# Stores and rotations on ScalarE's queue, ids loaded in quarters, and ScalarE's operations at other places

### What is the reference?

```python
e = stack([tbl_f[ids[:, f]] for f in range(39)], axis=1)      # (2048, 39, 16)
x0, xk = e, e
for idx, (W, b) in enumerate(params):                         # W: (39, fields of xk, 128)
    z = einsum('bhd,bkd,hks->bsd', x0, xk, W) + b[None, :, None]
    z = relu(z)
    if idx != 2:
        xk = z[:, :64, :]
        direct.append(z[:, 64:, :])
    else:
        direct.append(z)
logit = sum(concatenate(direct, axis=1), axis=-1)             # (2048, 256)
h = relu(concatenate([logit, dense_ctx], axis=1) @ W_top1 + b_top1)
h = relu(h @ W_top2 + b_top2)
y = h @ W_top3
```

### What does the change do?

Seven things change together: (1) `store_rows` and `rotations` are issued by ScalarE, the stores directly behind the stack copy at item 18 and the rotations at item 23, while SyncE keeps the replications, the ids and the logits; (2) transposes and stack copy come four items earlier (13 and 18 instead of 17 and 22); (3) the third layer's relu (`RELU2_PLACE`) comes at item 1 of the head of layer 2 instead of 5, and the other relus and lane sums move by one or two items; (4) in the middle of a chunk the three T items come at 0, 1 and 3 instead of 0, 2 and 4; (5) VectorE makes the rest of a V item three items after its product instead of four (`LAG`); (6) ids are loaded in four quarters with a semaphore for each, and each quarter is asked for before the chunk that gathers it; (7) where q is 2, GpSimd's gathers begin one G item later (`GATHER_PLACE`). In the first chunks the gathers follow the quarters too.

```diff
--- before.py
+++ after.py
@@ -54,17 +54,18 @@
 PRODS = 8
 HIS = 6
 LOS = 4
-SPREAD_PLACE = 5
-TRANSPOSE_PLACE = 17
-STACK_PLACE = 22
-DIRECT1_PLACE = 0
-RELU2_PLACE = 5
+SPREAD_PLACE = 6
+TRANSPOSE_PLACE = 13
+STACK_PLACE = 18
+ROT_PLACE = 23
+DIRECT1_PLACE = 2
+RELU2_PLACE = 1
 MAPS1_PLACE = 5
-DIRECT0_PLACE = 6
-GATHER_PLACE = 2
-SUM_PLACE = 8
-EARLY = 21
-LAG = 4
+DIRECT0_PLACE = 5
+GATHER_PLACE = 3
+SUM_PLACE = 7
+QUARTERS = [range(F * i // 4, F * (i + 1) // 4) for i in range(4)]
+LAG = 3
 H1 = 512
 H2 = 256
 DENSE = 16
@@ -84,7 +85,7 @@
 WHOLE, V, G = "whole", "V", "G"
 KINDS1 = [V, G, WHOLE, G, V, G, WHOLE, G, V, WHOLE]
 KINDS2 = [V, G, WHOLE, G, V, WHOLE, G, G, V, G]
-MID = "T0T0T00"
+MID = "TT0T000"
 HEAD2 = I1 - MID.count("T")
 LAYER1 = [(1, j, kind) for j, kind in enumerate(KINDS1)]
 LAYER0 = [(0, j, WHOLE) for j in range(I0)]
...
@@ -319,39 +320,39 @@
                hi[:, split_slot(q, c, k, HIS), :, :].bitcast(F32),
                ALU.subtract).then_inc(done, 1)
 
+        def store_rows(eng, n, parity):
+
+            eng.wait_ge(s_stack, n + 1)
+            eng.nop(nofuse=True)
+            if not isinstance(n, int) or n > 1:
+
+                eng.wait_ge(s_prod, upto(n - 2, I1 - 1))
+                eng.nop(nofuse=True)
+            for at_row, rows in ((0, F), (F, ROWS - F)):
+                eng.dma_start(x0rows[parity, at_row:at_row + rows, :], x0stack[0:rows, :]).then_inc(s_store, 16)
+
+        def rotations(eng, n, parity):
+
+            eng.wait_ge(s_store, 32 * (n + 1))
+            eng.nop(nofuse=True)
+            if not isinstance(n, int) or n > 0:
+                c = n - 2
+                eng.wait_ge(s_prod, upto(c, at(c, 0, I0 - 1)))
+                eng.nop(nofuse=True)
+
+            start = isinstance(n, int) and n == 0
+            groups = ((0, 2, s_rot_start), (2, T0 - 2, s_rot)) if start else ((0, T0, s_rot),)
+            for first, tiles, landed in groups:
+                for i in range(ROT):
+                    rows = x0rows[parity, T0 * i + first:T0 * i + first + 1, :]
+                    rows = bass.AP(rows.tensor, rows.offset, [[CHUNK, F], [1, tiles * CHUNK]])
+                    eng.dma_start(x0rot[F * i:F * (i + 1), first:first + tiles, :].rearrange("p a n -> p (a n)"),
+                                  rows).then_inc(landed, 16)
+
         @block.sync
         def _(sp):
 
...
-            def replicate(n, parity, then=False):
+            def replicate(n, parity):
 
                 c = n - 1
                 for j in list(range(HEAD2, I1)) + list(range(HEAD2)):
@@ -364,9 +365,6 @@
                         rows = bass.AP(rows.tensor, rows.offset, [[0, HALF], [1, 2 * CHUNK]])
                         sp.dma_start(pair(parity, j)[HALF * i:HALF * (i + 1), :, :].rearrange("p b n -> p (b n)"),
                                      rows).then_inc(s_rep[j], 16)
-                if then:
-                    store_rows(n + 1, 1 - parity)
-                    rotations(n + 1, 1 - parity)
 
             def spill(t):
 
@@ -374,17 +372,22 @@
                 sp.nop(nofuse=True)
                 sp.dma_start(logits[:, :, bass.ds(P * t, P)], logit[:, :, :]).then_inc(s_spill, 16)
 
-            def load_ids(t):
-                sp.wait_ge(s_gather, 16 * F * t)
-                sp.nop(nofuse=True)
-                sp.dma_start(ids_sb[:, :], ids[bass.ds(t, 1), :, :].rearrange("o p f -> (o p) f")) \
-                    .then_inc(s_ids, 16)
+            def load_ids(t, i):
+
+                first, fields = QUARTERS[i][0], len(QUARTERS[i])
+                if not isinstance(t, int) or t > 0:
+                    sp.wait_ge(s_gather[i], 16 * fields * t)
+                    sp.nop(nofuse=True)
+                sp.dma_start(ids_sb[:, first:first + fields],
+                             ids[bass.ds(t, 1), :, first:first + fields].rearrange("o p f -> (o p) f")) \
+                    .then_inc(s_ids[i], 16)
 
             def step(t, q):
                 c = Q * t + q
-                replicate(c + 1, (q + 1) % 2, items_of(c + 1) is not LAST_ITEMS)
-
-            sp.dma_start(ids_sb[:, :], ids[0]).then_inc(s_ids, 16)
+                replicate(c + 1, (q + 1) % 2)
+
+            for i in range(4):
+                load_ids(0, i)
...
-            store_rows(0, 0)
-            rotations(0, 0)
-            replicate(0, 0, then=True)
+            store_rows(sp, 0, 0)
+            rotations(sp, 0, 0)
+            replicate(0, 0)
+            store_rows(sp, 1, 1)
+            rotations(sp, 1, 1)
             step(0, 0)
+            load_ids(2, 0)
+            load_ids(2, 1)
             step(0, 1)
+            load_ids(2, 2)
             with sp.Fori(0, BT - 2) as t:
-                load_ids(t + 2)
-                for q in range(2, Q):
-                    step(t, q)
+                step(t, 2)
+                load_ids(t + 2, 3)
+                step(t, 3)
+                load_ids(t + 3, 0)
                 step(t + 1, 0)
+                load_ids(t + 3, 1)
                 spill(t)
                 step(t + 1, 1)
+                load_ids(t + 3, 2)
             for q in range(2, Q):
                 step(BT - 2, q)
             step(BT - 1, 0)
...
@@ -627,7 +640,8 @@
         def _(act):
             def spread(t):
 
-                act.wait_ge(s_gather, 16 * F * (t + 1))
+                for i in range(4):
+                    act.wait_ge(s_gather[i], 16 * len(QUARTERS[i]) * (t + 1))
                 wait_past(act, s_xt, Q * t)
                 for i in range(ROT):
                     nc.scalar.activation(emb_rot[:, :, F * i:F * (i + 1)].rearrange("p d f -> p f d"),
@@ -679,6 +693,9 @@
                         spread(t + 1)
                     if k == place(items, STACK_PLACE) and ahead:
                         stack_copy(c + 2)
+                        store_rows(act, c + 2, q % 2)
+                    if k == place(items, ROT_PLACE) and ahead:
+                        rotations(act, c + 2, q % 2)
                     if k == head + DIRECT1_PLACE:
                         relu_direct(ps_z1, 1, 0, q % 2, s_direct1)
```

More of the change, by code:

```diff
@@ L233, in dlrm_tower @@
         ps_h1 = (ps_v[:, 0, :], ps_v[:, 1, :], maps1[:, :], maps2[:, :])
-        s_ids = sem("s_ids")
+        s_ids = [sem(f"s_ids{i}") for i in range(4)]
         s_cin_w = sem("s_cin_w")
@@ L244, in dlrm_tower @@
         s_rep = [sem(f"s_rep{j}") for j in range(I1)]
-        s_gather = sem("s_gather")
+        s_gather = [sem(f"s_gather{i}") for i in range(4)]
         s_w0 = sem("s_w0")
@@ L322, in _ @@
         @block.sync
         def _(sp):
-            def store_rows(n, parity):
-                sp.wait_ge(s_stack, n + 1)
-                sp.nop(nofuse=True)
[L329 to L352, removed]
@@ L394, in _ @@
                 sp.dma_start(dst, src).then_inc(s_mlp_c, 16)
-            load_ids(1)
+            for i in range(4):
+                load_ids(1, i)
             sp.wait_ge(s_wlo, 1)
-            store_rows(0, 0)
-            rotations(0, 0)
-            replicate(0, 0, then=True)
+            store_rows(sp, 0, 0)
[3 more added lines that the diff above has]
+            rotations(sp, 1, 1)
             step(0, 0)
+            load_ids(2, 0)
+            load_ids(2, 1)
             step(0, 1)
+            load_ids(2, 2)
             with sp.Fori(0, BT - 2) as t:
-                load_ids(t + 2)
-                for q in range(2, Q):
-                    step(t, q)
+                step(t, 2)
+                load_ids(t + 2, 3)
+                step(t, 3)
+                load_ids(t + 3, 0)
                 step(t + 1, 0)
+                load_ids(t + 3, 1)
                 spill(t)
                 step(t + 1, 1)
+                load_ids(t + 3, 2)
             for q in range(2, Q):
@@ L431, in _, with gather @@
         def _(pool):
-            def gather(t, fields):
+            def gather(i, fields):
                 for f in fields:
@@ L436, in gather @@
                         emb[:, f, :], None, tables[f][:, :],
-                        bass.IndirectOffsetOnAxis(ap=ids_sb[:, f:f + 1], axis=0)).then_inc(s_gather, 16)
+                        bass.IndirectOffsetOnAxis(ap=ids_sb[:, f:f + 1], axis=0)).then_inc(s_gather[i], 16)
             def lane_sums(t, q):
@@ L468, in lane_sums, with step @@
                                        lanesum[:, :, 0:P], lanesum[:, :, P:half], ALU.add).then_inc(s_add, 1)
-            def step(t, q, tile=None, fields=()):
+            def step(t, q, tile=None, i=None):
                 c = Q * t + q
@@ L476, in step @@
                 start, summed = GATHER_PLACE if q == 2 else 0, SUM_PLACE
-                fields = list(fields)
+                fields = list(QUARTERS[i]) if tile is not None else []
                 for n, k in enumerate(mine):
@@ L480, in step @@
                         lane_sums(*((t, q - 1) if q else (t - 1, Q - 1)))
-                    if n == start and fields and not (isinstance(c, int) and c < 2):
-                        pool.wait_ge(s_ids, 16 * (tile + 1))
```

(21 more changed lines are left out.)

### What did one profiled run look like?

One profiled execution on the slowest core, in us unless ns is written; L12 is line 12 of the kernel. 1 busy time (PEld: TensorE's weight loads), 2 busy tenths in 40 slices (PEclk: granted clock), 3 DMA queues, 4 the chain that ended last, 5 costly groups with the idle time before them and its releaser, 6 DMA issues.

```text
span 2962.2 us, 34907 instructions
## 1 busy us (share of the span) xinstructions
PE 2531.0 (85%) x8424; PEld 1613.5 (54%) x8424; DVE 2206.9 (75%) x1943; ACT 1409.0 (48%) x1571; POOL 2130.5 (72%) x1332
## 2 busy tenths in 40 slices
PE   0788889888988988898898989889888888889989
PEld 0445555555555555565555555555555555556655
DVE  0677878787777787778787777878778787888772
ACT  1344544544444454544455454445445445554544
POOL 6667777776867867787786778777677877765650
PEclk9889999999999999999999999999999999999999
DMA  3867777776776877777777777777778777777740
GB/s 78 180 153 166 181 157 160 169 168 150 171 159 151 175 163 159 170 163 171 154 174 160 158 173 163 168 153 175 153 163 182 161 157 166 167 166 167 178 107 0
DMA packets 146688, 466.00 MB, mean 157 GB/s; under 512 B 37576, under 2 KB 52040, under 8 KB 138957
## 3 DMA queue, kind: packets, MB, share of 16 engines
q1 hardware_dynamic: 126622, 459.94, 68.7%
q0 software_dynamic: 19968, 5.15, 1.8%
HBM read 455.11 MB, written 9.84 MB: 157 GB/s over the span
## 4 chain that ended last, share of the span: by engine, by line
DMA 42%; DVE 18%; issue 14%; SPq 10%; PE 7%; POOL 2%; DVEq 1%; ACT 1%; POOLq 0%; ACTq 0%
DMA x0rot<-x0rows 18%; DMA x0rows<-x0stack 18%; DVE prod L563 7%; SPq L365 7%; DVE lo L318 6%; DMA ids_sb<-ids 5%; DVE ps_v L563 3%; DVE prod L543 2%; PE ps_z L762 2%; POOL lo L318 2%; SPq L351 1%; PE ps_z L787 1%; PE ps_z L791 1%; SPq L334 1%; DVEq L289 0%
## 5 line engine op out<-in xcount | busy, mean ns | idle before, releaser
L318 POOL TENSOR_TENSOR lo<-prod,hi 128x1024 fp32r<-128x1024 f32 x576 | 1374.0, 2388 | 598.8 <-ACT hi L662 367.9
L787 PE MATMUL ps_z<-hi,w_lo 128*128 128x512 f32 x1920 | 969.4, 505 | 138.6 <-ACT direct L655 135.2
L563 DVE TENSOR_TENSOR prod<-x0rep,maps 128x1024 f32<-128x1024 f32 x896 | 1049.0, 1214 | 36.2 <-DMA x0rep<-x0rows 31.9
L762 PE MATMUL ps_z<-prod,w_sb 128*128 128x512 f32 (+1 forms) x2176 | 1053.0, 610 | 14.3 <-DVE prod L543 14.3
L791 PE MATMUL ps_z<-lo,w_hi 128*128 128x512 f32 x1920 | 645.2, 418 | 215.1 <-POOL lo L318 121.0
L662 ACT ACTIVATE hi<-ps_v 128x1024 fp32r<-128x1024 f32 x384 | 393.7, 1025 | 870.9 <-DVE ps_v L563 850.7
L787 PE MATMUL ps_z<-hi,w_hi 128*128 128x512 f32 x1920 | 779.8, 406 | 0.0
L662 ACT ACTIVATE hi<-prod 128x1024 fp32r<-128x1024 f32 x576 | 606.3, 1057 | 314.7 <-DVE prod L563 305.0
L435 POOL DMA_INDIRECT emb<-tbl,ids_sb x624 | 599.5, 961 | 143.7 <-issue 108.4
L762 PEld LDWEIGHTS ps_z<-prod,w_sb 128*128 128x128 f32 (+1 forms) x2176 | 427.2, 196 | 357.7 <-issue 300.4
L543 DVE TENSOR_TENSOR prod<-ps_x,x0rot 117x1024 f32<-117x1024 f32 (+1 forms) x256 | 277.4, 1085 | 410.4 <-DMA x0rot<-x0rows 409.0
(11 more groups left out here) (54 smaller groups left out, 381.5 us busy)
## 6 DMA issues: line engine op xcount, KB each, us to landing
x0rep<-x0rows SPq DMA_DIRECT2D x1280, 256.0 KB, 7.0
x0rot<-x0rows SPq DMA_DIRECT2D x189, 546.0 KB
emb<-tbl,ids_sb POOLq DMA_INDIRECT x624
x0rows<-x0stack SPq DMA_DIRECT2D x64, 78.0 KB
x0rows<-x0stack SPq DMA_DIRECT2D x64, 42.0 KB
x0rep<-w_split SPq DMA_DIRECT2D x1, 1920.0 KB, 8.1
logits<-logit SPq DMA_DIRECT2D x15, 128.0 KB, 11.9
x0rep<-logits SPq DMA_DIRECT2D x1, 1920.0 KB, 7.7
```

Of the source, the lines that this page charges most:

```text
L318: op(lo[:, split_slot(q, c, k, LOS), :, :], product_of(q, c, k), hi[:, split_slot(q, c, k, HIS), :, :].bitcast(F32), ALU.subtract).then_in ...
L563: nc.vector.tensor_tensor(out, pair(parity, j), twice(maps), ALU.mult) \
L762: last = nc.tensor.matmul(z[:, :], w[0:rows, tile, :], x[0:rows, i, :], start=first and i == 0, stop=final and i == len(tiles) - 1)
L787: nc.tensor.matmul(z[:, :], w[:, row, i, :], hi[:, hi_slot, i, :], start=j == 0 and i == 0 and w is w_lo, stop=False)
```

### What were the times without the change?

| | |
|---|---|
| median of 3 executions | 2962.42 us (2961.41 to 2965.9) |
| the profiled execution, its own time | 2964.76 us |
| its span | 2962.2 us |
| mean granted TensorE clock | 0.956 of full speed |
| PE, DVE, POOL, ACT busy | 2531.0, 2206.9, 2130.5, 1409.0 us (85%, 75%, 72%, 48%) |
| queue of SyncE's transfers | 459.94 MB, 68.7% of the 16 engines' span |

### Faster or slower?

The edit cost 6.7% of the run time.

The changed kernel takes 3161.35 us (median of 4 executions, 3159.26 to 3165.85) against 2961.91 us for the kernel before (2959.94 to 2965.9): a ratio of 1.0674, with a 95% interval of 1.0655 to 1.0692. It is some 200 us slower. The profiled execution has a span of 3157.4 us, and the mean granted TensorE clock fell from 0.956 to 0.913.

A forecast was written before the change was run, and what follows sets the result against it. TensorE was to be the limit: 39.40 us busy plus 1.5 us of waits, 40.9 us per chunk instead of 43.4. Over some 62 chunks that takes 155 us off 2962, about 2807 us, range 2750 to 2885.

The forecast's parts named there:

- The ring of store and rotations: Once-per-chunk chain from SyncE's store through rotations to VectorE's rotated products, said to set the pace: 43.55 us between stores.
- the 6.4 us per chunk of waiting for rotated rows: VectorE's stand in each of 64 chunks, 409.0 us in all, expected to vanish with the store ahead of the replications.
- TensorE's and GpSimd's waits: TensorE's 2.1 us per chunk for ScalarE's relu, mostly to go; GpSimd's 169.3 us for ids, now loaded ahead in quarters.
- my gain of 155 us: Whole forecast saving: 40.9 us per chunk instead of 43.4, over some 62 chunks, off 2962 us.
- I expect TensorE to be the limit then, with 1.5 us of waits left: 40.9 us per chunk: Per chunk, TensorE's busy 39.40 us plus 1.5 us of remaining waits was to set the time, instead of 43.4 us.
- The way to the other side: ScalarE stands some 4 us at the chunk's last item for a slow store: about 3030 us; chance of slower 0.10.
- The floor: TensorE's busy 39.40 us of a 43.50 us stretch, taken as work that remains, so 40.9 us per chunk with waits.

### Why was the prediction wrong?

**What happened.** The change issues the three rotations (1.68 MB in rows of 14 KB) on ScalarE's queue at the moment when the last of twenty replications stand in SyncE's. They aren't needed for 30 us, and VectorE would come to the last replication after about 8, but the DMA engines serve both queues: from 4 to 16 us after the issue the rotations' queue moved 1.45 MB and the replications' 0.87 MB. The last replication landed after 21.3 us instead of 10.0 (medians), VectorE's wait for replicated rows rose from 31.9 to 730.8 us, and a chunk took 46.80 us instead of 43.55 in the stretch compared. Over some 62 chunks that is 201 us, and the kernel took 3161 us instead of 2962. The proof is in three runs that change only this: the rotations alone put back behind the replications, in SyncE's queue and at nearly the same moment, gave 2637 us, with the last replication landing after 10.1 us; the rotations on ScalarE's queue but four items later gave 2593 us; and the rotations at the same place in pieces of 2 KB gave 2630 us. This last one saved 532 us of time and 568 us of VectorE's wait, with the same bytes.

**The ring of store and rotations would be broken: right.** I said that the store would leave the ring and the 6.4 us per chunk of waiting for rotated rows would vanish. They did: 409 us became 63. The store's move alone, measured with the rotations back on SyncE, was worth 99 us (2736 to 2637).

**TensorE's and GpSimd's waits would go: right.** TensorE's 135.2 us behind the relu and GpSimd's 169.3 us behind the ids vanished. With both transfers back on SyncE and everything else changed the kernel took 2736 us, 231 us under the kernel before, more than the whole of my gain of 155 us.

**"I expect TensorE to be the limit then, with 1.5 us of waits left: 40.9 us per chunk": the step that failed.** The forecast was that a chunk would take TensorE's 40.9 us. Its sum has no term for replications that land later, and puts the overlap of rotations and replications at nothing: I asked what would be left of the old waits, and not what the transfers would meet at their new place. Measured, the chunk took 46.8 us, with VectorE standing 730.8 us in all for replicated rows. In the old order the rotations did not compete with the replications, since SyncE issued them behind, and only when the store had landed. The old ring was a cost, and it also kept the order. The rows before had the numbers for an estimate: the rotations alone took 12.43 us, the store queued behind the last replications 10.13 us, and the sum of 22.6 us is near the 21.1 us that the last replication then took. The ring that this makes is 46.8 us: 21.1 us for the last replication, 21.3 us of work until the next chunk's last issues (1513.14 to 1534.42), and 4.4 us of SyncE's issues.

**The way to the other side: half right.** I named the competition for the DMA engines, but let it act through ScalarE, standing at the chunk's last item for the store, with a chunk of 44.5 us and 3030 us in all. None of ScalarE's waits names the store; the victim was VectorE, by the replications, and 3161 us lie above that case too. I gave slower 10%.

**The floor was also wrong, on the other side.** From TensorE's 39.40 us in a stretch of 43.50 I took 40.9 us per chunk as the best to be had. With the rotations four items later the kernel took 2593 us, and a chunk some 38 us (2375 us for 7968 matmuls, at 128 in a chunk). Part of those busy microseconds was itself the result of stalls: over the chunks, TensorE was busy 2395 us before, at a granted clock of 0.95, and 2290 us in that faster kernel, at 1.00, with the same matmuls to within half a per cent. The line for the kernel before (window, length, busy us of PE, PEld, DVE, ACT and POOL, clock, DMA share, GB/s):

```profile
75.00:2820.00 2745.00, 2395.22 (x7994) 1534.28 (x7994) 2135.26 (x1878) 1335.03 (x1481) 2033.28 (x1256) 0.95 0.74 165
```

Where TensorE had stood for 8 us in the changed kernel, the granted clock fell from 1.00 to 0.65 in the mean and its matmuls took 0.63 us instead of 0.40. The Trainium skill, in "TensorE: Matmul & The Clock Gate", Part 1 (the HAM clock gate), says that the clock is gated to half by how busy the array has been; the fall to 0.65 after the 8 us without work agrees. So busy time read from a stalling kernel overstates the work.

**Why the parts don't add.** Everything but the new queue gave -231 us, the new queue with the old relu, gather and middle places and the old `LAG` +146 us (3111 against 2965), and both together +200 us. The ids in quarters and the earlier stack copy are in all three, so the first two are not separate parts. With the late replication in the ring, what the other places gain seems to go into VectorE's wait, which rose from 623.5 to 730.8 us from the one to the other; no run shows this by itself.

### What carries over to other kernels?

When a transfer moves to another queue, write down what is in flight at its new time, for which of them a consumer waits first, and how long the pieces of each are: one queue keeps an order that two queues don't. The transfer that isn't urgent should be issued after the urgent ones have landed, or go in short pieces; here either was worth more than 530 us. Busy time taken from a kernel whose TensorE stalls isn't a floor, since part of it was spent at the lower clock.

### What did the runs show of the hardware?

How two queues share the DMA engines here depends on the length of their pieces, at the same bytes. Beside replications in rows of 4 KB, rotations of the same 1.68 MB in pieces of 14 KB, of 8 and 6 KB, and of 2 KB made the kernel 3161, 2872 and 2630 us. The last replication landed after 21.3, 15.9 and 11.8 us in the median. In the stretch from 4 to 8 us after their issue the rotations moved 0.70, 0.54 and 0.25 of what the other queue moved (means over seven, seven and nine chunks). The Trainium skill states the rule in "DMA: Bandwidth & Descriptors", section "Queues, rings and completion order": each engine goes round the queues that have work and drains a whole packet from one before it turns to the next. The order of the times, landings and shares agrees with it; the turns themselves no trace here shows, nor how the pieces of a row are grouped into packets inside an engine.

A transfer on a queue of its own can overtake a backlog: with the rotations left behind the replications, moving only the 120 KB of stores per chunk from SyncE's queue to ScalarE's, and with it earlier, saved 99 us (2736 to 2637). In the changed kernel the rotations, which wait until the store has landed, were issued 6.0 us after it (1485.93 to 1491.97), where the store behind the replications had taken 10.13 us. How much of the 99 us is the queue and how much the earlier item no run tells apart.

A small transfer works as a probe of the queue in front of it: the 5 KB of ids, issued behind the last replications, took a median of 20.7 us to land in the changed kernel, 18.7 with pieces of 8 and 6 KB, 11.9 with pieces of 2 KB, and 9.2 with the rotations four items later. It tells the length of the queue and not whether anything urgent waits in it: with the rotations ahead of the ids in SyncE's own queue it was 18.7 us as well, and that kernel took 2637 us.
